# Experts that gather their own rows by an inverse list, results scattered per token, and spread rows saved inside the scan

**Profile.** The page is one execution under the profiler, slowest core; times in us unless marked ns, Lnnn a source line. Parts: engine busy times, 40 slices in busy tenths (PEclk is TensorE's granted clock), DMA queues, the critical chain, the costliest instruction groups (busy, mean ns, idle before and its releaser), DMA issues. The chain is left out here.

```text
span 3646.5 us, 65770 instructions
## 1 busy us (share of the span) xinstructions
PE 3175.2 (87%) x24499; PEld 1952.6 (54%) x24499; DVE 2714.3 (74%) x4135; ACT 2051.6 (56%) x3846; POOL 1007.3 (28%) x1025
## 2 busy tenths in 40 slices
PE   5888887089995769999999999999999857999997
PEld 2544435068885644344444444444444335888886
DVE  5999996133343656888888888888998056888888
ACT  3777772054453323478788888888888712333333
POOL 2999992722123610001111111111111210000000
PEclk7699997599997875789999999999999978999999
DMA  5132001322222553002121212121200000000001
GB/s 178 23 95 86 21 18 40 143 96 81 75 75 88 183 135 42 5 15 40 23 40 23 40 25 38 25 39 24 39 14 12 19 9 18 9 13 13 9 13 46
DMA packets 139440, 176.02 MB, mean 48 GB/s; under 512 B 59567, under 2 KB 106947, under 8 KB 137200
## 3 DMA queue, kind: packets, MB, share of 16 engines
q1 hardware_dynamic: 118832, 128.91, 14.4%
q0 software_dynamic: 19584, 42.14, 3.7%
q10 hardware_dynamic: 768, 1.57, 0.4%
HBM read 103.05 MB, written 69.73 MB: 47 GB/s over the span
## 5 line engine op out<-in xcount | busy, mean ns | idle before, releaser
L1845 DVE TENSOR_REDUCE row_max<-psum 128x2 f32<-128x1024 f32 (+2 forms) x1152 | 1272.0, 1134 | 193.0 <-PE psum L1719 132.4
L1798 ACT ACTIVATE probs_T<-psum 128x512 f32<-128x512 f32 (+3 forms) x2304 | 1155.4, 562 | 332.0 <-PE psum L1743 182.8
L1763 PE MATMUL psum<-probs_T,v_all 128*17 128x256 f32 (+1 forms) x8704 | 695.0, 387 | 0.6 <-issue 0.6
L1719 PE MATMUL psum<-k_rows,q_rows 48*128 48x512 f32 (+3 forms) x2304 | 653.5, 472 | 38.3 <-DVE row_max L1845 20.9
L1743 PE MATMUL psum<-q_rows,k_rows 50*128 50x512 f32 (+3 forms) x2304 | 679.4, 435 | 2.7 <-DMA q_rows<-max_parts 2.7
L385 POOL TENSOR_TENSOR h_times_a<-h_ring,a_turned 128x512 f32<-128x512 f32 x441 | 452.4, 1069 | 74.4 <-ACT h_ring L457 74.4
L1743 PEld LDWEIGHTS psum<-q_rows,k_rows 50*128 50x128 f32 x2304 | 331.5, 191 | 251.9 <-ACT probs_T L1798 207.4
L457 ACT ACTIVATE h_ring<-psum 128x512 f32<-128x512 f32 x592 | 351.8, 598 | 132.3 <-DVE psum L401 105.4
L2093 PE MATMUL psum<-x_T,w_part 128*128 128x512 f32 x1632 | 403.3, 396 | 23.7 <-POOL w_part L2153 23.7
L1719 PEld LDWEIGHTS psum<-k_rows,q_rows 48*128 48x128 f32 x2304 | 280.1, 195 | 261.8 <-issue 167.2
L401 DVE TENSOR_TENSOR psum<-psum,h_times_a 128x512 f32<-128x512 f32 x588 | 375.2, 692 | 21.7 <-POOL h_times_a L385 21.3
(11 more groups left out here) (226 smaller groups left out, 3432.8 us busy)
## 6 DMA issues: line engine op xcount, KB each, us to landing
w_raw<-in_w SPq DMA_DIRECT2D x16, 1024.0 KB
qk_rows<-qk_split SPq DMA_DIRECT2D x64, 256.0 KB, 3.3
q_rows<-qk_rows SPq DMA_DIRECT2D x42, 256.0 KB, 12.1
k_rows<-qk_rows SPq DMA_DIRECT2D x42, 256.0 KB, 17.1
x_spread<-x_rows SPq DMA_DIRECT2D x592, 16.0 KB
inbox<-zeros SPq DMA_DIRECT2D x8, 1024.0 KB, 6.8
xe_sb<-inbox SPq DMA_DIRECT2D x8, 1024.0 KB, 5.9
outbox<-ye_sb POOLq DMA_DIRECT2D x8, 1024.0 KB, 10.3
```

Of the source, the lines that this page charges most:

```text
L1719: last = pe.matmul(ps[:, bank_of_S(s, j), 0:width], q[at, b, i * P:(i + 1) * P], kk[at, b, mm * CH:mm * CH + width], start=True, stop=not ...
L1763: last = pe.matmul(ps[at:at + HD + 1, 7, lo:HALF], k.v[:, kt, 2 * (n // 4) + j, :], pt[:, u % RING_P, j, HALF * half + lo:HALF * (half + 1 ...
L1798: act.activation(pt[:, u % RING_P, j, o:CH], ps[:, S_BANKS + at_item % RING_ST, o:CH], ACT.Exp, scale=SCALE).then_inc(taken, 1)
L1845: dve.tensor_reduce(mx[:, n % 4, heads[0]:heads[-1] + 1, QT * c + i % QT, mm], ps[:, banks, 0:width], AX.X, ALU.max).then_inc(maxed, 1)
```

**Starting point.**

| what | value |
|---|---|
| time, median of 3 runs (lowest, highest) | 3644.38 us (3641.85, 3654.29) |
| profiled execution, its own time | 3648.04 us |
| span of the profile | 3646.5 us |
| busy, share of the span: TensorE, VectorE, ScalarE, GpSimd | 87%, 74%, 56%, 28% |
| TensorE's first transpose of expert 0 waited for the DMA xe_sb<-inbox | 103.0 us |
| SyncE waited for the DMA inbox<-stream,put | 81.2 us |
| xe_sb<-inbox, 1024 KB, from issue to landing | 5.9 us |
| outbox<-ye_sb, 1024 KB, from issue to landing | 10.3 us |
| VectorE, adding the results to the stream, waited for got<-outbox,take, 6 times | 22.7 us |

**Reference program.**

```python
# scan, 2048 steps, x is (1, 4096, 256), every second row used
h = tanh(h * A + xt[:, :, None] * Bm);  y = h @ c_sum + Dv * xt
# first mixture of experts: T=4096, E=8, K=2, HID=1024, cap = 1024
scores = softmax(xt @ wg);  gates_k, idx_k = top_k(scores, K)      # then normalised
m = one_hot(idx_k) in the order (k, token);  loc = cumsum(m) - 1 at each choice
valid = loc < cap                       # a row past an expert's 1024 places is dropped
disp[idx_k, loc] += xt * valid          # (E, cap, 256)
out = relu(disp @ w1 + b1) @ w2 + b2
y[t] = sum_k gates_k * valid * out[idx_k, loc]
```

**Modification.** The spread rows of the scan are saved in five runs instead of three, and all but the first are issued by SyncE inside the scan, as is the copy of `x_proj`. SyncE writes the normalised tiles to the first 4096 rows of `inbox` in token order during `project_out`. `route_tokens` makes one-hot products of each choice's place (64 matmuls of 128 by 128), which give for each of the 8192 places the token and the choice that fill it. From these come two lists: `take`, the token to gather, and `put`, the row of `outbox` (choice times 4096 plus token) to write. Each expert gathers its own 1024 rows with 8 indirect DMAs and scatters its results with 8; `outbox`, not `inbox`, is filled with zeros. `combine_and_project` reads `outbox` with plain DMAs, two tiles and both choices in one.

```diff
-X_RUNS = ((0, 8), (8, 32), (32, (WARM + LEN) // BX))
+X_RUNS = ((0, 8), (8, 16), (16, 24), (24, 32), (32, (WARM + LEN) // BX))
...
-            for i in range(1, len(X_RUNS)):
-                sp.wait_ge(x_low, DH * (i + 1))
-                for u in range(2):
-                    save_x(sp, k, a, i, u, x_parts(i))
-            sp.dma_start(a["x_proj"].rearrange("(h p) t -> p h t", p=P), k.xpT[:, :, WARM:WARM + TP]).then_inc(k.x_saved, 16)
...
             loaded = 0
             for blk in range(2, NBX):
+                if blk - 1 < len(X_RUNS):
+                    for u in range(2):
+                        save_x(sp, k, a, blk - 1, u)
+                elif blk - 1 == len(X_RUNS):
+                    sp.dma_start(a["x_proj"].rearrange("(h p) t -> p h t", p=P), k.xpT[:, :, WARM:WARM + TP]).then_inc(k.x_saved, 16)
...
-                    sp.dma_start(a["inbox"][loaded * 1024:(loaded + 1) * 1024, :].rearrange("(s p) c -> p s c", p=P),
-                                 k.zeros[:, :].unsqueeze(1).to_broadcast([P, 8, D])).then_inc(k.inbox_zeroed, 16)
+                    sp.dma_start(a["outbox"][loaded * 1024:(loaded + 1) * 1024, :].rearrange("(s p) c -> p s c", p=P),
+                                 k.zeros[:, :].unsqueeze(1).to_broadcast([P, 8, D])).then_inc(k.outbox_zeroed, 16)
...
+            for g in range(NG_LN):
+                rows = slice(g * LNG // 2, (g + 1) * LNG // 2)
+                norm.wait(sp, g)
+                sp.dma_start(a["inbox"][0:T, :].rearrange("(i p j) c -> p i (j c)", p=P, j=2)[:, rows, :],
+                             k.stream[:, :, :].rearrange("p (i j) c -> p i (j c)", j=2)[:, rows, :]).then_inc(k.rows_out, 16)
...
+            pool.iota(counts[:, 0:P], pattern=[[1, P]], base=0, channel_multiplier=0).then_inc(counted, 1)
+            pool.iota(counts[:, P:P + 2], pattern=[[1, 2]], base=0, channel_multiplier=2).then_inc(counted, 1)
+            pool.iota(counts[:, P + 2:], pattern=[[1, K_MOE * NPAIR], [0, 2]], base=1, channel_multiplier=0).then_inc(counted, 1)
+            pool.wait_ge(counted, 3)
+            pool.tensor_copy(k.lane[:, :], counts[:, 0:P]).then_inc(k.lists_ready, 1)
+            pool.tensor_copy(k.in_pair[:, :], counts[:, P:P + 2]).then_inc(k.lists_ready, 1)
+            pool.tensor_copy(k.pair_no[:, :], counts[:, P + 2:]).then_inc(k.lists_ready, 1)
...
+            pool.wait_ge(k.lists_ready, 3)
+            for i in range(4):
+                some = slice(i * CHUNK, (i + 1) * CHUNK)
+                pool.wait_ge(tiles_ready, i + 1)
+                pool.tensor_tensor(who[:, some, 0, :], in_tile[:, some, :], k.pair_no[:, some].unsqueeze(2).to_broadcast([P, CHUNK, NQ]),
+                                   ALU.mult).then_inc(high_ready, 1)
...
+            for m in range(NA):
+                if m % CHUNK == 0:
+                    pe.wait_ge(lanes_ready, m // CHUNK + 1)
+                    pe.wait_ge(low_ready, 2 * (m // CHUNK + 1))
+                    pe.wait_ge(high_ready, m // CHUNK + 1)
+                last = pe.matmul(ps[:, 3, 0:2 * NQ], in_lane[:, m, :], who[:, m, :, :].rearrange("p v q -> p (v q)"),
+                                 start=(m == 0), stop=(m == NA - 1))
+            last.then_inc(listed, 1)
...
+            act.wait_ge(k.lists_ready, 3)
+            for i in range(4):
+                act.wait_ge(tiles_ready, i + 1)
+                some = slice(i * CHUNK, (i + 1) * CHUNK)
+                for j in range(2):
+                    act.activation(who[:, some, 1, :].rearrange("p (i j) q -> p i j q", j=2)[:, :, j, :],
+                                   in_tile[:, some, :].rearrange("p (i j) q -> p i j q", j=2)[:, :, j, :], ACT.Copy,
+                                   scale=k.in_pair[:, j:j + 1]).then_inc(low_ready, 1)
...
-            dve.tensor_copy(k.put[:, :, :], slot[:, :, :]).then_inc(put_ready, 1)
-
-            s.link(dve, dve.tensor_tensor(row[:, :, :], row[:, :, :], valid[:, :, :], ALU.mult))
-            dve.tensor_copy(k.take[:, :, :], row[:, :, :]).then_inc(k.take_ready, 1)
+            s.link(dve, dve.tensor_copy(at[:, 0, :], slot[:, :, :].rearrange("p c n -> p (c n)")))
+            s.link(dve, dve.tensor_scalar(at[:, 1, :], at[:, 0, :], 7, None, ALU.logical_shift_right))
+            dve.tensor_scalar(at[:, 0, :], at[:, 0, :], P - 1, None, ALU.bitwise_and).then_inc(put_ready, 1)
+            s.link(dve, dve.tensor_copy(tile_of[:, :], at[:, 1, :]))
+            dve.wait_ge(put_ready, 1)
+            s.link(dve, dve.tensor_copy(lane_of[:, :], at[:, 0, :]))
+            dve.wait_ge(k.lists_ready, 3)
+            for i in range(4):
+                some = slice(i * CHUNK, (i + 1) * CHUNK)
+                dve.tensor_tensor(in_tile[:, some, :], k.lane[:, 0:NQ].unsqueeze(1).to_broadcast([P, CHUNK, NQ]),
+                                  tile_of[:, some].unsqueeze(2).to_broadcast([P, CHUNK, NQ]), ALU.is_equal).then_inc(tiles_ready, 1)
+            for i in range(4):
+                some = slice(i * CHUNK, (i + 1) * CHUNK)
+                dve.tensor_tensor(in_lane[:, some, :], k.lane[:, :].unsqueeze(1).to_broadcast([P, CHUNK, P]),
+                                  lane_of[:, some].unsqueeze(2).to_broadcast([P, CHUNK, P]), ALU.is_equal).then_inc(lanes_ready, 1)
+            dve.wait_ge(listed, 1)
+            s.link(dve, dve.tensor_copy(found[:, 0, :], ps[:, 3, 0:NQ]))
+            s.link(dve, dve.scalar_tensor_tensor(found[:, 1, :], found[:, 0, :], float(2 * P), ps[:, 3, NQ:2 * NQ], ALU.mult, ALU.add))
+            s.link(dve, dve.tensor_scalar(found[:, 2, :], found[:, 0, :], 0.0, float(2 * SLOTS + 2 * P), ALU.is_equal, ALU.mult))
+            s.link(dve, dve.scalar_tensor_tensor(found[:, 3, :], found[:, 1, :], float(-2 * P), found[:, 2, :], ALU.add, ALU.add))
+            s.link(dve, dve.tensor_copy(k.put[:, :], found[:, 3, :]))
+            dve.tensor_scalar(k.take[:, :], k.put[:, :], T - 1, None, ALU.bitwise_and).then_inc(k.take_ready, 1)
...
-            def load_x(e):
-                sp.dma_start(xe[:, :, :], a["inbox"][bass.ds(e * CAP, CAP), :].rearrange("(s p) d -> p s d", p=P)).then_inc(x_in, 16)
-
...
-            sp.wait_ge(k.scattered, 16 * K_MOE * NT)
-            load_x(0)
             with sp.Fori(0, E_MOE - 1) as e:
-                sp.wait_ge(turned, NQ * e + NQ)
-                load_x(e + 1)
...
-            pool.wait_ge(k.inbox_zeroed, 16 * 8)
-            for c in range(K_MOE):
-                for n in range(NT):
-                    pool.indirect_dma_start(out=a["inbox"], out_offset=bass.IndirectOffsetOnAxis(ap=k.put[:, c, n:n + 1], axis=0),
-                                            in_=k.stream[:, n, :], in_offset=None,
-                                            bounds_check=SLOTS - 1, oob_is_err=False).then_inc(k.scattered, 16)
+
+            def gather_x(e):
+                for n in range(ST):
+                    pool.indirect_dma_start(out=xe[:, n, :], out_offset=None, in_=a["inbox"][0:T, :],
+                                            in_offset=bass.IndirectOffsetOnAxis(ap=k.take[:, e * ST + n:e * ST + n + 1], axis=0),
+                                            bounds_check=T - 1, oob_is_err=True).then_inc(x_in, 16)
 
             def split_w1(e):
                 pool.wait_ge(w1_high, e + 1)
                 pool.tensor_tensor(w1[:, LOW, :, :], w1_raw[:, :, :], w1[:, HIGH, :, :].bitcast(F32), ALU.subtract).then_inc(w1_low, 1)
 
-            def body(e, more):
+            pool.wait_ge(k.take_ready, 1)
+            pool.wait_ge(k.rows_out, 16 * NG_LN)
+            gather_x(0)
+            split_w1(0)
+            pool.wait_ge(k.outbox_zeroed, 16 * 8)
+            for e in range(E_MOE):
                 pool.wait_ge(w2_high, e + 1)
                 pool.tensor_tensor(w2[:, LOW, :, :], w2_raw[:, :, :], w2[:, HIGH, :, :].bitcast(F32), ALU.subtract).then_inc(w2_low, 1)
-                if more:
+                if e + 1 < E_MOE:
+                    pool.wait_ge(turned, NQ * e + NQ)
+                    gather_x(e + 1)
+                if e >= 1:
+                    pool.wait_ge(y_out, 16 * ST * e)
+                    pool.sem_inc(y_free, 1)
+                if e + 1 < E_MOE:
                     split_w1(e + 1)
-                pool.wait_ge(saved, NY * e + NY + 2)
-                pool.dma_start(a["outbox"][bass.ds(e * CAP, CAP), :].rearrange("(s p) d -> p s d", p=P), ye[:, :, :]).then_inc(y_out, 16)
-                pool.wait_ge(y_out, 16 * e + 16)
-                pool.sem_inc(y_free, 1)
-
-            split_w1(0)
-            all_experts(pool, body)
+                for n in range(ST):
+                    if n % 2 == 0:
+                        pool.wait_ge(saved, NY * e + n // 2 + 1 + 2)
+                    pool.indirect_dma_start(out=a["outbox"], out_offset=bass.IndirectOffsetOnAxis(ap=k.put[:, e * ST + n:e * ST + n + 1], axis=0),
+                                            in_=ye[:, n, :], in_offset=None, bounds_check=SLOTS - 1, oob_is_err=False).then_inc(y_out, 16)
```

(76 more changed lines are left out.)

**Predicted.** The prediction took TensorE to bound the kernel almost everywhere, except for waits at three places touched by the change. Its terms, 16 + 56 + 9 = 81 us off 3644, gave 3563 us, range 3545 to 3586.

**Effect.** The kernel now needs 2.7% less time.

The changed kernel takes 3543.12 us (median of 4 runs, 3540.49 to 3551.64) against 3643.11 us for the kernel before (median of 4 runs): ratio 0.9726, 95% interval 0.9688 to 0.9764. The gain is about 100 us where 81 were forecast.

What follows compares the result with a forecast made beforehand.

Steps and rivals of the forecast that it cites:

- 56 us before the experts: Way to the first expert: replacing scatters by gathers takes off about 75 us, the lists cost 19 us, net 56 us.
- Before the scan, 16 us: End of the stage before the scan: TensorE's 19.09 us wait shrinks to some 2 us with saves moved, about 16 us off.
- Scatters replaced by gathers, 75 us: Before the experts: 64 issues (81.75 us, landing 5.9) become 8 gathers (10.3 us, landing 2.5), about 75 us off.
- The lists, 19 us net: Routing: comparisons 13 to 18 us, other list work 5; 21 us taken, a few hidden behind stores and a gap: 19 us.
- GpSimd off the path in the experts: Experts: 16 indirect issues, about 20 us per 50 us period with GpSimd busy some 10 us, stay off the path.
- The way to a slower kernel: Experts: GpSimd's indirect issues delay each expert's weights or results by 12 us, 96 us over 8, about 3660 us; slower 0.02.
- The combine, 9 us: Combine: plain loads bring VectorE's rows sooner, folded-weight loads queued behind take part back; about 9 us off.
- Attention and behind, 0 us: Attention and what follows: the prediction gave no term here, so no gain.

**Why the prediction had the side right and the size too small.**

The forecast was 81 us, from three waits of TensorE: 16 us before the scan, 56 us before the experts, 9 us in the combine. The median fell by 100 us, to 3543.12 us, just below the range, which ended at 3545. The main cause of the measured gain is the way to the first expert: in the kernel before, 64 indirect scatters on GpSimd at 1.28 us each stood ahead of it, and now 8 gathers do. From the first indirect DMA to the first transpose it took 88.6 us and takes 12.5. With half of the scatters left out of the kernel before, this stretch fell by 40.9 us, which is 32 times 1.28. Less the 23.6 us that the new lists cost, this way gave 52.4 of the 103.6 us in the profiled runs, the combine behind the experts 29.3, the scan 16.9 and attention with what follows 6, while the experts lost 1. What came beyond the forecast comes mainly from the combine, 20.3 us above its 9; the lists, which cost 4.6 us more than forecast, hid part of that in the total.

- **Before the scan, 16 us: right.** The scan begins 17.4 us sooner and 16.9 us are kept behind it. With this part alone in the kernel before, routing began 16.4 us sooner and the first expert 16.3, and the ratio was 0.9949; attention began 13.1 us and the profiled run ended 9.4 us sooner, so it is not shown that all of it is kept to the end.
- **Scatters replaced by gathers, 75 us: right.** 76.0 us by the two stretches above. The 2.5 us that the forecast gave the last gather to land was a guess; from the last gather's end to the first transpose it took 2.0 us.
- **The lists, 19 us net: too small by 4.6 us.** They put off the first indirect DMA by 23.6 us. Two steps failed. The part that was to hide behind the stores of the folded weights hid nothing, as GpSimd's first indirect DMA came 3.5 us after VectorE's last routing result in the kernel before and as soon (3.3 us) in the kernel after. And the comparisons took 20.3 us, where 13 to 18 were forecast: VectorE was slowed while GpSimd multiplied beside it. With GpSimd made to wait, the same comparisons took 13.5 us, but the list was complete no sooner (24.6 us after VectorE's first cast, against 24.2), as GpSimd's products then stood behind them. The casts, the last products and the closing arithmetic took 3.3 us, less than the 5 of the forecast.
- **GpSimd off the path in the experts: right.** From first transpose to last result it is 407.7 us with 16 indirect DMAs for each expert, and it was 406.7. The way to a slower kernel, weights delayed by 12 us in each expert, did not come.
- **The combine, 9 us: this is the term that failed, 29.3 us.** The prediction read only VectorE's waits for rows. It missed the work that stands behind the gathers in GpSimd's own program: 48 gathers of 1.32 us ahead of the first subtraction of the rotated projections, for which VectorE stood 15.78 us. Putting 16 of these gathers behind that subtraction, in the kernel before, took 16.5 us off the stage and left the waits for rows as they were. The other 12.8 us are near the 9 that were forecast for rows that come sooner, and near the 12.2 us by which VectorE's waits for rows fell (22.7 to 10.5); they were not measured apart. With the gathers put back in the changed kernel, in place of SyncE's plain loads, this stretch, taken from the last expert's result to the first score of attention, took 185.6 us, as before the change (185.5), against 156.2.
- **Attention and behind, 0 us: 6 us in the profiled runs.** No instruction there was changed; the first 100 us of attention ran at a mean granted clock of 0.67 and not 0.52. The change alone does not bring that: the changed kernel with GpSimd's products made to wait ran them at 0.50, and its attention took 1565.7 us, against 1566.5 before the change and 1562.7 after. What sets it was not found.

The Trainium skill, DMA: Bandwidth & Descriptors, section "SWDGE vs HWDGE vs iDMA", says that DMAs issued from GpSimd have their descriptors computed in software by its cores, and those from SyncE by hardware. The traces agree in what an issue costs each engine, though they do not show what computes it: 64 gathers of 128 rows held GpSimd busy for 66.7 us in the combine of the kernel before, and six loads of 512 KB took SyncE 3.39 us after it. A plain store of 1024 KB issued from GpSimd took it only 0.90 us, so the number of issues, 64 against 16, plays a part beside the engine. Plain loads issued from GpSimd were not tried.

**What to carry to other kernels.**

An indirect DMA costs its issuer's time whether or not anybody waits for its data, here 1.3 us for 128 rows; count what stands behind it in the same engine's program, as well as who waits for the rows. When prefetches are taken off an engine, look at that engine's next instruction for another engine, and in a kernel that keeps them issue only as many as are needed before it. Where a stage cannot begin before a row of scatters has been issued, each one fewer brought it forward by its issue time, here 1.28 us; the gathers and the scatters that GpSimd now issues while TensorE works on the experts made them only 1 us longer in all.

**What the runs showed of the hardware that was not expected.**

In the routing, VectorE and GpSimd slowed each other on bf16 operations over two SBUF operands. Side by side, comparisons of 1024 elements a partition took up to 2.92 us and of 2048 up to 3.98; alone they took 1.22 and 2.28 us; GpSimd's product of 1024 took 2.87 us and alone 1.90. The Trainium skill, GPSIMD Engine Reference, section "Key points", says that GpSimd shares its SBUF interfaces with VectorE and contends with it in a mode of two ports or with two SBUF inputs; these numbers agree, and say what price it has here.

The granted clock of TensorE in attention is no property of the code of attention alone, which is the same in all kernels here. Windows of the first 100 us of attention (PE, PEld, DVE, ACT, POOL busy, then the mean granted clock) in the kernel before, the kernel after, the kernel after with gathers put back, the kernel before with half of the scatters, and the kernel after with GpSimd's products made to wait:

```profile
1333.00:1433.00 100.00, 86.23 (x489) 39.61 (x486) 67.73 (x71) 30.53 (x63) 2.42 (x4) 0.52 0.45 58
```

```profile
1235.00:1335.00 100.00, 87.61 (x626) 41.16 (x626) 78.10 (x82) 39.28 (x82) 2.40 (x4) 0.67 0.44 58
```

```profile
1265.00:1365.00 100.00, 88.40 (x666) 41.75 (x666) 81.15 (x84) 40.69 (x86) 2.41 (x4) 0.70 0.43 59
```

```profile
1295.00:1395.00 100.00, 84.63 (x480) 39.46 (x481) 66.50 (x70) 29.10 (x61) 1.97 (x4) 0.52 0.46 58
```

```profile
1235.00:1335.00 100.00, 89.78 (x502) 40.80 (x502) 69.04 (x72) 31.14 (x64) 2.41 (x4) 0.50 0.43 58
```

TensorE was about equally busy in all five (85 to 90 us of 100), at a mean clock that ran from the lower of its two levels up to 0.70 (1.2 GHz is 0.50, 2.4 GHz is 1.00), and attention as a whole took 1566.5, 1562.7, 1541.6, 1574.2 and 1565.7 us. The kernel before alone ran from 3621.43 us at a mean clock of 0.926 to 3660.04 us at 0.915. So gains of 15 us are better read from the marks of a stage than from the total, as was done here. The marks come from one profiled run of each kernel; where that matters, compare them with runs in which the stage was not edited.
